# Layer 0's sums over the embedding dimension move from VectorE to ScalarE

### Which function is being tuned?

```
x0 = xk = gathered rows                       # batch 1024, fields m = 32, d = 16
for W in (W0, W1, W2):                        # 64 units each
    xk = relu(einsum('bmd,bhd,mhk->bkd', x0, xk, W))
    z.append(sum(xk, axis=d))                 # "the sums over d"
h = relu(concat(z, dense) @ W_top1 + b_top1)
h = relu(h @ W_top2 + b_top2)
score = h @ W_top3
```

### What does the change do?

The 32 pieces of layer 0's sum are put on ScalarE for pairs 4 to 15, sixteen before the squares of the next pair and sixteen after them. A semaphore `summed0` tells when they are done. VectorE's reduction of layer 0 goes away for these pairs; the one reduction that covered layer 0 of pair 4 and layer 1 of pair 3 now covers only the latter. `pieces_out`, which receives the discarded elementwise results, grows by one tile.

```diff
@@ wait_reduced
             elif n == 1 and not (isinstance(p, int) and p < 4):
                 engine.wait_ge(summed1, p - 3)
+            elif n == 0 and not (isinstance(p, int) and p < 4):
+                engine.wait_ge(summed0, p - 3)
@@ sums_of
-                    piece = nc.scalar.activation(pieces_out[:, n - 1, DIM * r:DIM * r + DIM],
+                    piece = nc.scalar.activation(pieces_out[:, n, DIM * r:DIM * r + DIM],
                                                  y[n][:, DIM * r:DIM * r + DIM], ACT.Relu,
                                                  accum_out=zt[:, bass.ds(p + n, 1), n, r])
                 if some.stop == ROWS:
-                    piece.then_inc(summed2 if n == 2 else summed1, 1)
+                    piece.then_inc((summed0, summed1, summed2)[n], 1)
@@ scalar, both_layers
                 p = pair(i, n)[0]
+
+                sums_of(0, p, range(ROWS // 2))
                 squares_of(i, n + 1)
+                sums_of(0, p, range(ROWS // 2, ROWS))
                 sums_of(2, p - 2)
@@ scalar, after the last both_layers
             last = PAIRS - 1
+            sums_of(0, last)
             sums_of(2, last - 2)
@@ vector
+            def reduce_1(p):
+                dve.wait_ge(relued[1], p + 1)
+                nc.vector.tensor_reduce(zt[:, p + 1, 1, :], y[1][:].rearrange("p (r d) -> p r d", d=DIM), AXX,
+                                        ALU.add).then_inc(reduced, 1)
@@ vector, layer1
-                    if t == 4:
-                        if isinstance(p, int) and p == HALVED + 1:
-                            reduce_together(HALVED, 2)
-                        elif not (isinstance(p, int) and p == HALVED):
-                            reduce_0(p)
+                    if t == 4 and isinstance(p, int) and p == HALVED + 1:
+                        reduce_1(HALVED)
```

More of the change, by code:

```diff
@@ L94, in cin_tower @@
         score_last = sb("score_last", [1, GROUP])
-        pieces_out = sb("pieces_out", [P, 2, HALF])
+        pieces_out = sb("pieces_out", [P, 3, HALF])
         banks = ctx.enter_context(nc.psum_tensor("banks", [P, 8, HALF], F32))
@@ L153, in cin_tower @@
         reduced = sem("reduced")
+        summed0 = sem("summed0")
         summed1 = sem("summed1")
```

### What did one profiled run look like?

The page is one execution under the profiler, slowest core; times in us unless marked ns, Lnnn a source line. Parts: engine busy times, 40 slices in busy tenths (PEclk is TensorE's granted clock), DMA queues, the critical chain, the costliest instruction groups (busy, mean ns, idle before and its releaser), DMA issues.

```text
span 622.3 us, 11697 instructions
## 1 busy us (share of the span) xinstructions
PE 604.6 (97%) x3762; PEld 255.9 (41%) x3764; DVE 586.4 (94%) x307; ACT 266.2 (43%) x1772; POOL 430.0 (69%) x262
## 2 busy tenths in 40 slices
PE   6899999999999999999999999999999999999998
PEld 2555656554334333433334333333333333343334
DVE  1489999999999999999999999999999999999995
ACT  0303020222174644817365471736457182654541
POOL 5778788788888888888888888888888870000000
PEclk9999999999999999999999999999999999999999
DMA  6547347657748185573918467391856739184300
GB/s 216 151 147 207 121 119 248 207 137 259 233 112 290 46 252 169 172 250 98 299 44 259 155 191 235 89 300 59 237 171 179 243 102 284 48 249 157 77 4 0
DMA packets 61013, 106.07 MB, mean 170 GB/s; under 512 B 16417, under 2 KB 28306, under 8 KB 60962
## 3 DMA queue, kind: packets, MB, share of 16 engines
q1 hardware_dynamic: 48306, 97.34, 49.2%
q10 hardware_dynamic: 4464, 6.01, 3.6%
q0 software_dynamic: 8192, 2.11, 3.0%
HBM read 72.68 MB, written 2.10 MB: 120 GB/s over the span
## 4 chain that ended last, share of the span: by engine, by line
PE 80%; DVE 11%; issue 3%; POOL 2%; DMA 2%; ACT 1%; SPq 1%; DVEq 0%
PE banks L896 52%; PE banks L784 8%; PE banks L869 7%; DVE prod L612 6%; PE banks L765 5%; DVE prod L624 4%; PE banks L795 2%; POOL emb L253 2%; PE banks L907 2%; PE banks L918 1%; DMA xrep<-x_scratch 1%; SPq L291 1%; DMA emb<-in_table,rows_sb 1%; ACT squares L437 0%; DMA x_scratch<-emb 0%
## 5 line engine op out<-in xcount | busy, mean ns | idle before, releaser
L253 POOL DMA_INDIRECT emb<-in_table,rows_sb x256 | 429.5, 1678 | 77.9 <-issue 77.6
L612 DVE TENSOR_TENSOR prod<-xrep,yrep 128x2048 f32<-128x2048 f32 x207 | 457.6, 2284 | 1.6 <-PE banks L896 1.6
L896 PE MATMUL banks<-prod,w_sb 128*64 128x512 f32 x1664 | 375.1, 594 | 3.7 <-DVE prod L612 2.1
L896 PEld LDWEIGHTS banks<-prod,w_sb 128*64 128x64 f32 x1664 | 116.4, 137 | 231.4 <-issue 203.7
L519 ACT ACTIVATE pieces_out<-y_all 128x16 f32<-128x16 f32 x800 | 159.0, 204 | 1.3
L519 ACT ACTIVATION_READ_ACCUMULATOR pieces_out<-y_all (+1 forms) x800 | 152.2, 190 | 0.0
L437 ACT ACTIVATE squares<-banks 128x1024 f32<-128x1024 f32 x60 | 58.2, 1024 | 83.3 <-PE banks L765 83.3
L869 PE MATMUL banks<-prod,w_sb 128*64 128x256 f32 x768 | 87.1, 381 | 2.9 <-DVE prod L624 1.9
L624 DVE TENSOR_TENSOR prod<-xrep,banks 128x2048 f32<-128x2048 f32 x28 | 62.0, 2279 | 12.2 <-DMA xrep<-x_scratch 12.2
L869 PEld LDWEIGHTS banks<-prod,w_sb 128*64 128x64 f32 x768 | 53.7, 137 | 35.5 <-issue 7.4
L784 PE MATMUL banks<-squares,w_sb 128*64 128x512 f32 (+1 forms) x272 | 63.6, 568 | 0.2 <-ACT squares L447 0.2
(11 more groups left out here) (51 smaller groups left out, 110.7 us busy)
## 6 DMA issues: line engine op xcount, KB each, us to landing
xrep<-x_scratch SPq DMA_DIRECT2D x112, 512.0 KB, 6.9
yrep<-y_all SPq DMA_DIRECT2D x94, 256.0 KB, 4.5
xrep<-x_scratch SPq DMA_DIRECT2D x32, 256.0 KB, 4.2
emb<-in_table,rows_sb POOLq DMA_INDIRECT x256
yrep<-y_all ACTq DMA_DIRECT2D x10, 256.0 KB, 4.4
yrep<-y_all SPq DMA_DIRECT2D x14, 128.0 KB
x_scratch<-emb SPq DMA_DIRECT2D x52, 32.0 KB
w_sb<-in_w ACTq DMA_DIRECT2D x2, 512.0 KB, 5.7
```

The source lines that it names most:

```text
L253: nc.gpsimd.indirect_dma_start(emb[slot][:, j * DIM:j * DIM + DIM], None, table, bass.IndirectOffsetOnAxis(ap=rows_sb[:, JS * p + j:JS * p ...
L612: nc.vector.tensor_tensor(prod[t % RING][:], xr[:, t:t + 1, :].to_broadcast([P, SS, COLS]), yr[:], ALU.mult).then_inc(prod_ready, 1)
L896: mm = nc.tensor.matmul(to[UNITS * c:UNITS * c + UNITS, :], w[:, t, s, :], prod[t % RING][:, s, HALF * c:HALF * c + HALF], start=(t == 0 a ...
```

### How long did it take before?

| | before |
|---|---|
| time, median of 3 runs | 624.59 us (624.1 to 625.1) |
| profiled execution: time, span | 624.11 us, 622.3 us |
| TensorE (PE) busy | 604.6 us, 97% |
| VectorE (DVE) busy | 586.4 us, 94% |
| ScalarE (ACT) busy | 266.2 us, 43% |
| GpSimd (POOL) busy | 430.0 us, 69% |
| granted TensorE clock | 1.00 in every stretch |
| DVE reductions 128x512 (L652) | 12 of 0.68 us, from 39.1 to 569.0 us |
| ACT pieces 128x16 (L519) | 800 of 204 ns; in one run of them the first starts at 355.11 us, the 17th at 358.29 us |
| yrep<-y_all transfers of 256 KB | 4.5 us to landing |

### Faster or slower?

The edit cost 0.84% of the run time.

| | before | after |
|---|---|---|
| median of 12 runs each | 624.94 us (623.55 to 626.18) | 630.30 us (626.78 to 632.16) |
| ratio, 95% interval | | 1.0084 [1.0071, 1.0097] |
| profiled execution: time, span | 624.11, 622.3 us | 630.64, 628.8 us |

A forecast was written before the change was run, and what follows sets the result against it. The prediction took VectorE to bound the steady part, with TensorE close behind. Gains of 3.3 us (TensorE following), 1.65 us (lead in the ring) and 0.6 us (last pair) made 5.5 us, giving 619.1 us, range 617.0 to 622.0 us.

The forecast's parts named there:

- VectorE sets the pace, with TensorE some 0.3 us behind it in each pair.: Steady part: VectorE, without gaps, bounds each pair; TensorE, nearly as full, can follow by 0.26 to 0.34 us per pair.
- 3.3 us over eleven pairs: Steady pairs: gain from TensorE following VectorE's removed reductions, taken as 0.30 us in each of eleven pairs.
- 0.26 us of slack for TensorE: TensorE's waiting in one pair of 36.35 us, from product rows of 13.88 and 3.58 us against 1.72 us each.
- VectorE can run ahead by 1.65 us, and keeps it, and the last pair gains 0.60 us.: VectorE leads by 1.65 us until the four-product ring is full; the last pair, without next layer 0, gains 0.60 us.
- The sixteen pieces in front go into 3.62 us of waiting ahead of the squares.: ScalarE before the squares: sixteen pieces end about 3.2 us later than before, absorbed by 3.62 us of waiting.
- The sixteen behind the squares cost nothing.: ScalarE after the squares: the next ReLU, which waited 3.03 us, moves some 0.2 us; its rows are read much later.
- The way to a slower kernel that I named: Late squares (0.4 us) and ReLUs (0.2 us) delay TensorE in eleven pairs, about 631 us; chance of slower 0.06.

### Why was the prediction wrong?

The forecast was 619.1 us, 0.9% faster; the kernel takes 630.3 us, 0.8% slower. **The main cause of the loss is a standstill of ScalarE at the jump back of its loop, with sixteen new pieces between it and the squares that TensorE needs.** (A piece is one of the 32 ScalarE instructions that sum layer 0 of a pair; the squares are ScalarE's squares of TensorE's sums for the next pair.) ScalarE stood still for 5.32 us ahead of pair 8 (5.01 us before the change), then ran 3.2 us of pieces, and TensorE waited 3.32 us for the squares and ran at a granted clock of 0.54 to 0.60 from 322 to 326 us: 5.09 us in that one pair. At pair 4 another standstill did the same on a smaller scale, 1.37 us. With the loop written out and nothing else changed the kernel took 623.4 us, and with the pieces of the two affected pairs put behind the squares it took 622.6 us, against 624.9 us before the change. The reason why nothing was gained in the other pairs is that TensorE set their pace.

- *"VectorE sets the pace, with TensorE some 0.3 us behind it in each pair."* Wrong, and this alone would have spoiled the forecast: the term "3.3 us over eleven pairs" was zero. TensorE's distance from pair to pair was 36.34 and 35.95 us in turn wherever it waited for nothing, in all six kernels that were run, whatever VectorE had to do. With neither the reductions nor the pieces the kernel took 623.2 us, a gain of 0.23%, and VectorE waited 5.1 us for TensorE where it had waited 0.3. Both engines had shown no gap, and I had read 0.26 us of slack for TensorE from merged rows: 13.88 us for eight products where eight rows of 1.72 us make 13.76, and 3.58 us for two. But the longer rows were TensorE's own time. They stayed 3.58 us after the change, and also (311.10 to 314.68 us) in the kernel with neither, where VectorE was ahead. The Trainium skill's page "TensorE: Matmul & The Clock Gate", section "Wait — 56ns, not 53.3ns?", has 215.7 ns from start to start for 512 columns at the higher clock; 64 of them would be 13.80 us, an estimate from that figure. This trace agrees with it in the rows of 8 and of 64 matmuls, 215 and 217 ns each; the row of 16 ahead of the next pair's sums has 224.
- What hid this is the lead in the ring of four product buffers. By its own work VectorE was indeed the slower one before the change, 36.28 us for a pair against TensorE's 36.15. But it lost only 0.13 us in each pair, with products lying ready, and TensorE first waited for one at 564.69 us. A slower engine with a lead does not set the pace until the lead is used up.
- *VectorE can run ahead by 1.65 us, and keeps it, and the last pair gains 0.60 us.* Somewhat too large: 1.81 us was gained between the last sums and the last contractions, after the change and also with neither reductions nor pieces, where 2.25 us was forecast. With 0.60 us for the last pair's reduction, 1.21 us is left for the lead. That is near what VectorE had lost since the ring was last full at 190.85 us, ten pairs of 0.13 us (an estimate from the distances above); the 1.65 us was read in one pair, at one product. This is the whole value of freeing VectorE.
- *The sixteen pieces in front go into 3.62 us of waiting ahead of the squares.* Right for eight of ten pairs, wrong for two, and this is the step that turned a small gain into a loss. I took one steady pair as a model of all. At pair 8 the loop jumps back, and the trace before already had ScalarE idle for 5.01 us there, for no reason that a wait would name, with squares that started as soon as it was over. At pair 4 ScalarE first issues four transfers (3.98 us of issuing in the trace before, 3.95 after); before the change it then waited only 0.23 us for the sums, and with the pieces in front TensorE waited 1.30 us. The spare time was spent already at exactly these two pairs.
- *The sixteen behind the squares cost nothing.* Right: with all 32 pieces behind the squares at two pairs, and sixteen at the others, TensorE's pairs kept their length, but for 0.15 us at pair 8.
- The way to a slower kernel that I named (late squares and ReLUs, 631 us) had the right link. Its time is near the measured one by luck: it spread 0.6 us over eleven pairs, and the loss was 1.37 and 5.09 us in two pairs and nothing in the others, part of it a lower clock that I had not foreseen.
- The remaining 1.6 us of the profiled difference is a slower clock in the last 9 us, 0.76 from 620 to 625 us. It is not tied to the change. The same matmuls of the dense network were as slow (3.3 to 3.4 us) in the profiled executions of three of the six kernels: the changed one, the one with neither reductions nor pieces, and the one with all pieces behind the squares at two pairs. They took 1.81 us before the change, with the sums made twice, and with the loop written out. Why it falls in some and not in others stays open.

That the jump back is what makes ScalarE stand still is shown by the run with the loop written out: the 5.3 us vanish at pair 8, and no other standstill takes its place. The trace shows the place as well: 5.60 us pass between the loop's branch and the first instruction of the next round. But a jump back alone is not enough, since those of TensorE, VectorE and SyncE took 0.3 us in the trace before; what sets ScalarE's apart was not tested. What happens inside is not in any trace here. The Trainium skill's page "Runtime: NRT & Kernel Launch", section "Instruction fetch mechanics", says that a taken branch to instructions no longer held near the engine makes it fetch them by DMA before it goes on. The measured behaviour of ScalarE agrees with that: 4.87 to 5.32 us at the only jump back of a loop of four pairs' instructions, in each of the five kernels with the loop. That a fetch fills this time is not shown.

### What carries over to other kernels?

When two engines both show no gap, find the pace from the distance between the same instruction in successive rounds, and compare it with each engine's own sum; slack of a few tenths out of merged rows is not slack. If the slower engine has a lead in the buffers, find out how long it lasts: until then the other engine sets the pace. Before work is put into another engine's waiting time, look at that time in every round, and above all in the first round of a loop and right after its jump back, where "issue" idle time may have used it up. Work that nothing waits for soon belongs behind the instruction that the critical engine needs, not in front of it.

### What did the runs show of the hardware?

- ScalarE stood still for 4.87 to 5.32 us at the one jump back of its loop; with the loop written out, the same place had no such gap. At the end of the last round, where the branch does not jump, ScalarE went on at once (459.46 us after a ReLU from 458.97). The jumps back of TensorE, VectorE and SyncE took 0.3 us.
- A TensorE wait of 3.3 us was followed by about 4 us at a granted clock of 0.54 to 0.60, which cost another 1.77 us in one run; in the run with pieces and reductions both, the first matmuls after the wait took 2.09 us in place of 1.15, at a granted clock of 0.50, and the pair lost 6.26 us (42.61 - 36.35) for 3.20 us of waiting.
- Waits of 1.30 and 1.05 us at pair 4 were followed by rows of the usual length.
- Four transfers of 256 KB issued by ScalarE itself kept its sequencer for 3.3 to 4.0 us, and its next instruction came after them.
- 32 pieces more on ScalarE in each pair left the mean of VectorE's products at 2.285 us, against 2.284 before.
